# The first stage of a conditioned transformer block reordered: x loaded first, its squares summed unfolded, the first norm's broadcast ahead of the network

**Trace summary.** How to read it: one execution, slowest core, us unless ns; L and a number is a source line. 1 busy time by engine, 2 the same in 40 slices (tenths; PEclk the granted TensorE clock), 3 DMA queues, 4 the chain that set the end, 5 groups by cost and what they waited for, 6 DMA issues and landing times.

```text
span 311.5 us, 3727 instructions; the slowest of 8 cores (309.0 to 311.5 us)
## 1 busy us (share of the span) xinstructions
PE 278.8 (89%) x1396; PEld 138.8 (45%) x1396; DVE 174.5 (56%) x272; ACT 139.6 (45%) x220; POOL 12.4 (4%) x26
## 2 busy tenths in 40 slices
PE   0279959999999998999998669999999999999995
PEld 0279933446444443222324624444444444444442
DVE  0294979997999569752367483634343434341113
ACT  1523757452426657679687053433333333331110
POOL 0002100000000001020100200000000000000000
PEclk9999999996899999999999559999999999999999
DMA  6999989299910330007505505053200000000003
GB/s 161 340 331 318 324 244 251 52 118 120 119 20 2 64 156 16 3 0 201 221 1 202 204 0 202 0 204 110 92 2 0 1 2 0 0 0 2 0 0 135
DMA packets 8272, 32.86 MB, mean 105 GB/s; under 512 B 1184, under 2 KB 4896, under 8 KB 6176
## 3 DMA queue, kind: packets, MB, share of 16 engines
q1 hardware_dynamic: 8256, 32.64, 38.4%
HBM read 27.92 MB, written 1.05 MB: 93 GB/s over the span
## 4 chain that ended last, share of the span: by engine, by line
PE 62%; DVE 10%; issue 9%; DMA 9%; ACT 5%; SPq 3%; POOLq 1%; POOL 1%; ACTq 0%; DVEq 0%
PE ring L410 20%; PE pair L410 14%; PE pair L615 13%; PE ring L532 7%; DMA mods_w<-in_t 7%; DVE mx L992 4%; PE pair L500 3%; PE pair L502 2%; DMA attn_area<-qhl 2%; PE pair L451 1%; PE ring L418 1%; DVE attn_area L888 1%; ACT osb L756 1%; DVE y L1024 1%; ACT x2T L645 1%
## 5 line engine op out<-in xcount | busy, mean ns | idle before, releaser
L410 PE MATMUL pair<-nx,attn_area 128*128 128x512 f16 x192 | 44.8, 392 | 2.4 <-DVE nx L946 2.4
L615 PE MATMUL pair<-hT,attn_area 128*128 128x512 f16 x192 | 43.7, 379 | 0.0
L992 DVE TENSOR_REDUCE mx<-pair 128x1 f32<-128x512 f32 x64 | 39.3, 681 | 7.5 <-PE pair L500 7.2
L410 PE MATMUL ring<-nx,attn_area 128*128 128x512 f16 x192 | 42.7, 379 | 0.0
L749 ACT ACTIVATE probs<-pair 128x512 f32<-128x512 f32 x64 | 33.1, 603 | 2.8 <-PE pair L502 2.5
L532 PE MATMUL ring<-probs,v 128*64 128x512 f32 x128 | 31.0, 604 | 2.1 <-ACT osb L756 2.0
L410 PEld LDWEIGHTS pair<-nx,attn_area 128*128 128x128 f16 x192 | 19.2, 100 | 26.7 <-DVE nx L946 2.7
L615 PEld LDWEIGHTS pair<-hT,attn_area 128*128 128x128 f16 x192 | 18.8, 98 | 22.7
L410 PEld LDWEIGHTS ring<-nx,attn_area 128*128 128x128 f16 x192 | 18.8, 98 | 22.7
L410 PE MATMUL ring<-nx,wqkvo 128*128 128x512 f16 x96 | 23.6, 410 | 3.3 <-DVE nx L944 3.1
L810 ACT CAST hT<-qb 128x512 f16<-128x512 f32 x16 | 9.9, 618 | 32.9 <-DVE qb L1086 32.9
(11 more groups left out here) (123 smaller groups left out, 330.3 us busy)
## 6 DMA issues: line engine op xcount, KB each, us to landing
mods_w<-in_gud SPq DMA_DIRECT2D x4, 1536.0 KB, 8.4
mods_w<-in_t SPq DMA_DIRECT2D x1, 3072.0 KB, 15.1
attn_area<-qhl SPq DMA_DIRECT2D x24, 128.0 KB, 7.0
stage<-in_gud SPq DMA_DIRECT2D x2, 1536.0 KB, 8.7
probs<-in_gud SPq DMA_DIRECT2D x2, 1536.0 KB, 8.3
probs<-in_w_proj SPq DMA_DIRECT2D x4, 512.0 KB, 9.1
mods_w<-in_t SPq DMA_DIRECT2D x1, 2048.0 KB, 20.5
attn_area<-in_wqkvo SPq DMA_DIRECT2D x2, 1024.0 KB, 25.4
```

The costliest lines, as they stand in the source:

```text
L410: mm = nc.tensor.matmul(ps, lhs(p, k), rhs(q, k), start=(k == 0 and p + q == 0), stop=(k == KT - 1 and (p, q) == PARTS[-1]))
L615: mm = nc.tensor.matmul(bank[m], wdn[:, f // GF % 4, p, f % GF, m * P:(m + 1) * P], hT[:, q, f % 3, :], start=(f == 0 and p + q == 0), sto ...
L992: nc.vector.tensor_reduce(mx[:, h, t:t + 1], bank[n], AX_X, ALU.max).then_inc(bank_free[n], 1)
```

**Starting point.**

| | before |
| --- | --- |
| median of 3 runs | 313.22 us (312.72 to 313.37) |
| profiled execution, its own time | 313.32 us |
| its span, slowest core (core 2) | 311.5 us (other cores 309.0 to 311.1) |
| TensorE busy in the span | 278.8 us (89%) |
| VectorE busy | 174.5 us (56%) |
| ScalarE busy | 139.6 us (45%) |
| mean granted TensorE clock, share of full | 0.967 on the slowest core, 0.967 to 0.978 on all |
| first projection of q and k starts | 44.20 us |

**Computes.**

```python
cq = activation_quant(c)                 # 8-bit, scale from max|c|
wq = weight_quant(w_proj)                # round(w / mean|w|) in -1, 0, 1
scale, shift = split(cq @ wq.T + b_proj)
x = x * rsqrt(mean(x*x) + 1e-6) * rms_weight * (1 + scale) + shift
```

```python
h = silu(cond @ t1_w1 + t1_b1)           # the network of the norm: layer 0
scale, shift = split(h @ t1_w2 + t1_b2)  # layer 1
nx = x * rsqrt(mean(x*x) + 1e-5) * w_norm1 * (1 + scale) + shift
q, k, v = nx @ wq + bq, nx @ wk + bk, nx @ wv + bv     # 16 heads of 32
x = x + softmax(rope(q) @ rope(k).T / sqrt(32)) @ v @ wo + bo
x = x + (gelu(nx2 @ w_gate) * (nx2 @ w_up)) @ w_down   # nx2: second adaptive norm
```

**Change tried.** x is loaded ahead of the network's first layer. The first sum of squares is no longer folded: TensorE sums each of the four tiles of squares as it comes (16 matmuls instead of 4). The embedding's products wait for one ternary tile at a time, with the loop over `k` outermost. The whole first layer of the network (four output tiles) now stands behind the first norm's broadcast; before, three of its tiles stood ahead of the embedding and the fourth ahead of the broadcast. The second sum of squares moves ahead of the network's second layer, and its last fold stands behind the reading of the first layer's result. ScalarE takes the second squares and the exponential before it splits the weights of the network's second layer.

```diff
-            sp.dma_start(mods_w[:, 0:KT, :], w["t1"][:, 0:KT, :]).then_inc(t1_in[0], 16)
             sp.dma_start(xT[:, :, :], w["x"]).then_inc(x_in, 16)
+            sp.dma_start(mods_w[:, 0:KT, :], w["t1"][:, 0:KT, :]).then_inc(t1_in[0], 16)
...
-            def sum_squares(i, ps):
-                pe.wait_ge(folded, (KT - 1) * (i + 1))
+            def x_squares_sum(ps):
+                for k in range(KT):
+                    pe.wait_ge(squared, k + 1)
+                    for t in range(TT):
+                        mm = nc.tensor.matmul(ps[:, t:t + 1], x2T[:, k, t * P:(t + 1) * P], ones[:, 0:1], start=(k + t == 0), stop=(k + t == 2 * KT - 2))
+                mm.then_inc(ssq_done, 1)
+            def folded_sum(ps):
+                pe.wait_ge(folded, KT - 1)
                 for t in range(TT):
                     mm = nc.tensor.matmul(ps[:, t:t + 1], x2T[:, 0, t * P:(t + 1) * P], ones[:, 0:1], start=True, stop=True)
                 mm.then_inc(ssq_done, 1)
+            def embedding(ps):
+                pe.wait_ge(cond_step, 5)
+                for k in range(KT):
+                    pe.wait_ge(tern_done, 2 * k + 2)
+                    for m in range(2 * KT):
+                        for n, (weights, vector) in enumerate(((above, cint16), (below, ncint16))):
+                            mm = nc.tensor.matmul(ps[:, m:m + 1], weights[:, k, m * P:(m + 1) * P], vector[:, k:k + 1],
+                                                  start=(k + m + n == 0), stop=(k == KT - 1 and m == 2 * KT - 1 and n == 1))
+                mm.then_inc(emb_done, 1)
...
             pe.wait_ge(vecs_in, 16)
+            x_squares_sum(bank[3])
+            embedding(bank[2])
+            broadcast(0, bank[4])
             pe.wait_ge(t1_in[0], 16)
-            mlp_layer(0, 0, bank[0], range(KT - 1))
-            pe.wait_ge(cond_step, 5)
-            pe.wait_ge(tern_done, 2 * KT)
-            layer(bank[2], 0, range(2 * KT), ...).then_inc(emb_done, 1)
-            sum_squares(0, bank[3])
-            mlp_layer(0, 0, bank[0], [KT - 1], KT - 1).then_inc(mlp1, 1)
-            broadcast(0, bank[4])
+            mlp_layer(0, 0, bank[0], range(KT)).then_inc(mlp1, 1)
             pe.wait_ge(t1_in[1], 16)
+            pe.wait_ge(ssq_set, 1)
+            folded_sum(bank[3])
             pe.wait_ge(silu_done, 1)
             mlp_layer(0, 1, bank[1], range(T1_WHOLE))
-            sum_squares(1, bank[3])
...
# ScalarE
             squares(0, xT, lambda k: act.wait_ge(x_in, 16))
+            act.wait_ge(emb_step, 5)
+            squares(1, xT, lambda k: act.wait_ge(scaled, k + 1), bias=emb[:, KT:2 * KT])
+            exponential(0)
             act.wait_ge(t1_in[1], 16)
             for k in range(KT):
                 nc.scalar.activation(t1_split[:, 0, k, :], t1_w2[:, k, :], ACT.Copy, scale=W_SCALE).then_inc(t1_hi, 1)
-                if k == 0:
-                    exponential(0)
-            act.wait_ge(emb_step, 5)
-            squares(1, xT, ...)
...
# VectorE
             for k in range(KT):
                 ternary(k)
-            for k in range(1, KT):
-                fold(0, k)
+            token_sums(0, [(bank[3][:, 0:TT], TT)], 1e-6)
...
-            token_sums(0, [(bank[3][:, 0:TT], TT)], 1e-6)
+            dve.wait_ge(bcast_done, 1)
+            for k in range(KT):
+                nc.vector.scalar_tensor_tensor(out=xT[:, k, :], in0=xT[:, k, :], scalar=emb[:, k:k + 1], in1=bank[4], ...).then_inc(scaled, 1)
+            nc.vector.tensor_tensor(shift_bo[:, :], emb[:, KT:2 * KT], vec("bo"), ALU.add).then_inc(emb_step, 1)
+            fold(1, 1)
+            fold(1, 2)
             dve.wait_ge(mlp1, 1)
             nc.vector.tensor_tensor(z[:, 0, :], bank[0][:, 0:KT], vec("t1_b1"), ALU.add).then_inc(z_set, 1)
-            t1_low(0)
+            fold(1, 3)
             silu(0)
...
-            dve.wait_ge(bcast_done, 1)
-            (scaling of x, shift_bo, the three folds)
-            t1_low(1)
-            t1_low(2)
-            t1_low(3)
             token_sums(1, [(bank[3][:, 0:TT], TT)], 1e-5)
+            for k in range(KT):
+                t1_low(k)
```

More of the change, by code:

```diff
@@ L297, in _ @@
                 sp.dma_start(wp[:, k, :], w["w_proj"][k]).then_inc(wp_in[k], 16)
+            sp.dma_start(xT[:, :, :], w["x"]).then_inc(x_in, 16)
             sp.dma_start(mods_w[:, 0:KT, :], w["t1"][:, 0:KT, :]).then_inc(t1_in[0], 16)
-            sp.dma_start(xT[:, :, :], w["x"]).then_inc(x_in, 16)
             sp.dma_start(ident32[:, :], w["ident32"]).then_inc(ident_in, 16)
@@ L459, in _ @@
             pe.wait_ge(vecs_in, 16)
+            x_squares_sum(bank[3])
+            embedding(bank[2])
+            broadcast(0, bank[4])
             pe.wait_ge(t1_in[0], 16)
-            mlp_layer(0, 0, bank[0], range(KT - 1))
-            pe.wait_ge(cond_step, 5)
-            pe.wait_ge(tern_done, 2 * KT)
-            layer(bank[2], 0, range(2 * KT), [(lambda k, m: above[:, k, m * P:(m + 1) * P], cint16),
-                                              (lambda k, m: below[:, k, m * P:(m + 1) * P], ncint16)]).then_inc(emb_done, 1)
-            sum_squares(0, bank[3])
-            mlp_layer(0, 0, bank[0], [KT - 1], KT - 1).then_inc(mlp1, 1)
-            broadcast(0, bank[4])
+            mlp_layer(0, 0, bank[0], range(KT)).then_inc(mlp1, 1)
             pe.wait_ge(t1_in[1], 16)
+            pe.wait_ge(ssq_set, 1)
+            folded_sum(bank[3])
             pe.wait_ge(silu_done, 1)
             mlp_layer(0, 1, bank[1], range(T1_WHOLE))
-            sum_squares(1, bank[3])
             pe.wait_ge(t1_lo, KT)
@@ L671, in _ @@
                 nc.scalar.activation(t1_split[:, 0, k, :], t1_w2[:, k, :], ACT.Copy, scale=W_SCALE).then_inc(t1_hi, 1)
-                if k == 0:
-                    exponential(0)
-            act.wait_ge(emb_step, 5)
-            squares(1, xT, lambda k: act.wait_ge(scaled, k + 1), bias=emb[:, KT:2 * KT])
             high(1)
@@ L841, in fold @@
                 if k > 1:
-                    dve.wait_ge(folded, i * (KT - 1) + k - 1)
+                    dve.wait_ge(folded, (i - 1) * (KT - 1) + k - 1)
                 nc.vector.tensor_tensor(x2T[:, 0, :], x2T[:, 0, :], x2T[:, k, :], ALU.add).then_inc(folded, 1)
@@ L900, in _ @@
             dve.wait_ge(emb_step, 7)
-            token_sums(0, [(bank[3][:, 0:TT], TT)], 1e-6)
+            dve.wait_ge(bcast_done, 1)
+            for k in range(KT):
+                nc.vector.scalar_tensor_tensor(out=xT[:, k, :], in0=xT[:, k, :], scalar=emb[:, k:k + 1], in1=bank[4],
+                                               op0=ALU.mult, op1=ALU.mult).then_inc(scaled, 1)
+            nc.vector.tensor_tensor(shift_bo[:, :], emb[:, KT:2 * KT], vec("bo"), ALU.add).then_inc(emb_step, 1)
+            fold(1, 1)
+            fold(1, 2)
             dve.wait_ge(mlp1, 1)
             nc.vector.tensor_tensor(z[:, 0, :], bank[0][:, 0:KT], vec("t1_b1"), ALU.add).then_inc(z_set, 1)
-            t1_low(0)
+            fold(1, 3)
             silu(0)
@@ L910, in _ @@
             nc.vector.tensor_tensor(z16[:, 1, :], z[:, 0, :], z16[:, 0, :], ALU.subtract).then_inc(z_split, 1)
-            dve.wait_ge(bcast_done, 1)
+            token_sums(1, [(bank[3][:, 0:TT], TT)], 1e-5)
             for k in range(KT):
[L913 to L917, removed]
-            t1_low(1)
-            t1_low(2)
-            t1_low(3)
-            token_sums(1, [(bank[3][:, 0:TT], TT)], 1e-5)
+                t1_low(k)
             def low(m, quarters):
```

**After the run.** The kernel now needs 1.9% more time.

The changed kernel took 319.32 us (median of 10 runs, 318.36 to 320.0), the kernel before 313.3 us beside it. The ratio is 1.0189 (95% interval 1.0169 to 1.0209): slower by about 6.0 us. Some executions are disturbed on one die and much slower, and the ratios leave them out: for the run with x loaded second again this leaves two of four executions, and the run with twelve more matmuls has no undisturbed trace (its profiled execution took 710 us).

The account below looks back on a forecast made before the run. TensorE was taken as the bound: first layer ending at 35.6 us, then 0.9, 1.85, 5.25, 1.76 and 1.93, put the second broadcast's end at 47.3 instead of 41.1 us. With 6.2 us lost, 319.4 us, range 317.2 to 321.0.

Parts of the forecast that it names:

- TensorE sets the end of this stage: First stage: TensorE is hardly idle from 17.3 us until the second broadcast ends at 41.1 us; `normalise` and projections wait for it.
- VectorE loses three folds, but it was not the bound here: First sum of squares: unfolding takes three folds of 0.69 us off VectorE, which did not bound this stage.
- The earlier load of x: Start of the stage: x lands at about 17.2 us instead of 20.1, a gain spent at once on the unfolded sum.
- The stage's terms: TensorE's line: squares about 7.2 us, broadcast 2.05, first layer 7.0, bias and last fold 0.9; end 47.3 instead of 41.1.
- The q and k transfers move along: Behind the second broadcast: these transfers and the second network's load only shift, so nothing takes the 6.2 us back.
- The strongest way to the other side: One-column loads and products flow faster together, second norm holds projections: scaled x's 1.3 us remains, 311.9 us; faster 5%.

**Why the prediction was right, and where a step failed.**

The kernel was forecast to take 319.4 us and took 319.32; the forecast range, 317.2 to 321.0, holds it. That closeness is in part luck: the stage's loss was forecast 0.5 us too large, and a loss of 1.4 us behind the stage was not seen, of which the slowest core's time shows only a part.

**"TensorE sets the end of this stage": right.** From its first work on x or on the network, at about 17 us, to the end of the second broadcast TensorE is hardly idle: busy for 23.05 of 23.84 us before (core 2) and 27.67 of 28.63 us after (core 0). With the unfolded sum alone put into the old kernel, TensorE's rows grew by 5.1 us (6.96 - 1.85), the stage ended 4.5 us later and the time rose from 313.11 to 317.97 us; 1.2 us of that rise come from behind the stage, as below, so that it is nearly 5.1 us is in part chance.

**The main cause, outright.** Every item of TensorE's work in this stage stands in one line almost without gaps, and the change lengthened the line by the unfolded sum. The new order gives TensorE the squares of x as its first work at 17.6 us, for 6.96 us where the folded sum took 1.85, and puts the 6.8 us of the network's first layer behind the first broadcast; before, 5.25 us of that layer ran in this opening. The second broadcast therefore ends at 46.1 us instead of 40.4 (medians of the cores): 5.7 us, against a whole loss of 6.6 us on the median core and 6.0 us in the metric. But the unfolded sum is not the only thing that can cost this time. Unfolding alone, in the old order, cost 4.9 us; the new order with the sum folded cost 6.2 us (319.28 against 313.11); both together cost no more than the second.

**"VectorE loses three folds, but it was not the bound here": the step that falls short.** In the old order this was so. In the new one the folds would have been the bound, because no other work stands ahead of the sum in TensorE's line. With the sum folded again in the new order the kernel took 319.28 us, no less than with it unfolded (319.32), and TensorE sat idle for 8.16 us until VectorE's last fold at 23.5 us. The forecast's sum for the changed kernel stands, but it reads as if the longer sum were what the change pays for. In the new order unfolding is free, and whoever had folded the sum again on the strength of the forecast would have won nothing.

**What the new order costs without the unfolding.** When three of the first layer's four tiles were put back ahead of the folded sum, the stage ended at 45.9 us instead of 47.1 and the kernel took 1.0173 times the time before, still far from the 1.0085 of the old order with x loaded first. TensorE then waited 3.74 us for the folds of the scaled x, since the new order asks for the second sum ahead of the network's second layer; in the old order this wait was 0.17 us. So the place of the second sum seems to cost too, but no run moved it alone.

**The earlier load of x: right in its sum, but not a gain in itself.** The forecast said that x lands 3 us earlier and that this is spent at once. ScalarE began the squares at 16.80 us instead of 20.09. In the changed kernel with the load put back, the time rose to 1.0292 of before, 3.2 us more. In the old order, x loaded first alone cost 2.6 us (315.67 us), since TensorE began with the network, whose weights then landed behind x. Here the load order has to follow the order of TensorE's work.

**The stage's terms: nearly right.** For the later end of the stage 6.2 us were forecast and 5.7 measured as a median. On the chain of waits the squares took 6.96 us for 7.2, the first broadcast 1.92 for 2.05, the network's first layer 6.63 for 7.0, the bias and the last fold 0.94 (34.78 to 35.72) for 0.9. The forecast added durations of timeline rows, and each row there runs a little past the start of the next (the first layer lasts 6.83 us as a row and 6.63 on the chain), so such a sum comes out too long.

**"The q and k transfers move along": missed by 1.4 us.** The forecast took it that everything behind the stage only shifts. The stretch from the second broadcast to the long run of maxima took 38.0 us before and 39.4 after. About 1.0 us of the difference is one wait: ScalarE, about to convert the third piece of q and k, waits for the transfers of an earlier piece. ScalarE's timeline before (core 4):

```profile
74.08 1.14 ACT L697 CAST qhl<-y 128x512 f16<-128x512 f32 x2 [3.80 <-DMA attn_area<-qhl]
```

after (core 4):

```profile
80.95 1.14 ACT L712 CAST qhl<-y 128x512 f16<-128x512 f32 x2 [4.57 <-DMA attn_area<-qhl]
```

with the sum unfolded alone (core 0):

```profile
80.02 1.14 ACT L705 CAST qhl<-y 128x512 f16<-128x512 f32 x2 [4.86 <-DMA attn_area<-qhl]
```

and with the sum folded again in the new order (core 0):

```profile
80.26 1.14 ACT L704 CAST qhl<-y 128x512 f16<-128x512 f32 x2 [3.74 <-DMA attn_area<-qhl]
```

The wait goes with the unfolded sum and not with the order: medians over the cores are 4.7 to 4.9 us in the three kernels with it and 3.9 us in the four without it, and the whole stretch took 39.1 to 39.4 us in the first group and 37.9 to 38.3 in the second. The transfer that ended the wait landed 8.49 us after its issue in the kernel after and 8.43 with the sum unfolded alone, but 7.38 before and 7.31 with the sum folded again (all on core 0). The other 0.4 us lie between the second broadcast and ScalarE's first reading of q and k: 10.4 us after against 9.9 before as medians, in a piece where the cores of one run differ by up to 1.5 us. So unfolding gains 1.0 us in the new order's stage (46.1 against 47.1 us) and yet nothing in the time. What links the sum and the later wait is open. Twelve more matmuls in TensorE's idle time at the start of the kernel before, which lengthen the program by as much, changed the time by a factor of 1.0006 (0.9980 to 1.0032); 1 us would be 1.0032. So the length of the program is an unlikely link, but not ruled out.

**The strongest way to the other side did not come.** It had the scaled x set the end and the one-column products flow faster when they stand together, so that the kernel would gain 1.3 us. The scaling did begin 1.9 us earlier (28.26 us) than in the trace of before (core 2):

```profile
30.15 2.71 DVE L913 SCALAR_TENSOR_TENSOR xT<-xT,emb,pair 128x512 f32<-128x512 f32 x4
```

But the second sum did not come earlier by that, since in TensorE's line the whole first layer stands ahead of it. A one-column float32 record took 0.21 to 0.22 us wherever it stood in the stage (6.96 / 32, 6.83 / 32, 5.26 / 24).

The Trainium skill, "TensorE: Matmul & The Clock Gate", section "Weight-path perf modes — Fast Weight Load (FWL) and DoubleRow", says that the fast load of stationary blocks applies to full 128-column blocks that are not FP32 and brings nothing for FP32. The rows agree in direction: 64 float16 products of the embedding took 1.71 us on the chain, 27 ns each, where 32 records of the float32 sum took 6.96 us, 218 ns each. They do not separate the load of the block from the rest of a float32 product.

**What to carry to other kernels.**

In a start-up stage where one engine is busy without a gap, write down its line of work with durations and ask of each item when its inputs are there, and issue the loads in the order of that line: here x first cost 2.6 us under the old line, and x second cost about 3 us under the new one. A step that frees another engine (here three folds of VectorE) by giving work to the full one costs nearly its whole duration, unless the full one would have stood idle at that place. To learn which of two coupled changes costs the time, undo each one in the new version and do each one in the old version: here unfolding cost 4.9 us in one order and nothing in the other, and no single undoing would have shown both.

**What the runs showed of the hardware.**

**The stage seems to run at TensorE's lower clock, though the rows say 1.00.** This is a reading of the rows; no run was made to test it. The table by stretches of the kernel after (core 0): start and end, length, busy time of each engine with its instructions, then the granted clock, the DMA share and GB/s.

```profile
28.00:35.00 7.00, 6.77 (x33) 6.68 (x32) 4.29 (x9) 2.63 (x4) 0.00 (x0) 1.00 0.98 323
...
51.00:53.00 2.00, 2.00 (x6) 0.76 (x5) 1.16 (x3) 1.97 (x4) 0.00 (x0) 1.00 1.02 258
...
62.00:68.00 6.00, 6.00 (x29) 2.72 (x28) 4.98 (x8) 2.40 (x4) 0.00 (x0) 1.00 0.36 66
...
82.00:84.00 2.00, 2.00 (x6) 0.76 (x5) 1.79 (x3) 0.65 (x2) 0.00 (x0) 0.50 1.16 128
```

At 82 to 84 us the granted clock is 0.50, the 1.2 GHz level, and 2 us hold 6 matmuls of 512 columns. At 51 to 53 us the row says 1.00, but again only 6 fit. At 62 to 68 us, also at 1.00, there are 29 in 6 us, about 10 in 2 us. So by its matmuls the stretch at 51 us ran at the level of the row with 0.50. So a 1.00 in these rows can stand for either level, at least before the first drop, at 79 us. It fits that the one-column float32 records of the second network, at 75.8 us, took 3.89 us for 32 (0.12 us each), against 0.21 in the first stage. What TensorE did before the clock rose was almost only one-column products, busy by the rows from 17.6 to 46.2 us, and then, after a gap to 49.3 us, its first 15 or so products of 512 columns, up to about 55 us. An estimate from these rows: at the higher level the 24 records of the unfolded sum would have cost 24 x 0.12 = 2.9 us instead of 5.1.

The Trainium skill, "TensorE: Matmul & The Clock Gate", section "What's actually happening", says that the throttled state is the default and that activity releases it. The matmuls of 512 columns at the start of the projections agree by their durations (6 in 2 us at first, about 10 in 2 us later); the rows' granted clock does not show it.
